# ScalarE writes the layer norm's rows, and a new order of work at the border of two layers

## The edit

ScalarE takes over the writing of `xn` for groups 2 to 7, as x times rstd plus `nmr`, where VectorE forms `nmr` = -mean times rstd. In the border the gelus of both groups come first, one table load and block 0's seeds behind them; the chunks of block 1 no longer stand behind block 0's root on VectorE. GpSimd, TensorE and ScalarE get matching orders.

```diff
+        nmr = sb("nmr", [P, 8])
 # GpSimd, head
-                for j in BEFORE:
-                    slot(n8, 0, l, j, True, False)
+                stage(n8, 0, l, 0, True)
+                stage(n8, 0, l, 1, True)
+                for c in range(4):
+                    add(n8, 0, c)
+                stage(n8, 0, l, 2, True)
+                for c in range(3):
+                    add(n8, 1, c)
+                for c in range(4):
+                    norm(n8, 0, c)
+                add(n8, 1, 3)
+                for c in range(4):
+                    norm(n8, 1, c)
 # TensorE, head
-                turn_qk(n8, 0, 0, True)
                 qk_proj(n8, 1, 3, True)
                 v_proj(n8, 1, 0)
-                turn_qk(n8, 0, 1, True)
                 if g8:
                     ff_down(g8, NG - 1)
+                turn_qk(n8, 0, 0, True)
                 v_proj(n8, 1, 1)
+                turn_qk(n8, 0, 1, True)
+                qk_proj(n8, 2, 0, True)
                 turn_qk(n8, 0, 2, True)
                 turn_qk(n8, 0, 3, True)
-                qk_proj(n8, 2, 0, True)
 # ScalarE
+            def norm_write(g8, n):
+                s = 4 * (n % 2)
+                act.wait_ge(f_rooted, g8["rooted"] + n - 1)
+                act.wait_ge(f_back, g8[1] + n - 1)
+                for q in range(4):
+                    ins = act.activation(xn[:, n % 2, q, :], PT[0][:, q * P:(q + 1) * P], ACT.Identity, bias=nmr[:, s + q:s + q + 1],
+                                         scale=rstd[:, s + q:s + q + 1])
+                ins.then_inc(f_normed, 1)
 # ScalarE, groups (last_groups likewise)
-                    for c in range(3):
-                        gelu(g8, n, c)
+                    gelu(g8, n, 0)
+                    norm_write(g8, n + 1)
+                    gelu(g8, n, 1)
+                    gelu(g8, n, 2)
                     norm_out(g8, n + 1)
 # ScalarE, head
                 if g8:
+                    norm_write(g8, NG - 1)
                     gelu(g8, LATE, 1)
                     norm_out(g8, NG - 1)
...
                 copy_v(n8, 0, 1, True)
-                load_exp_ln()
-                seeds(n8, 0)
                 square(n8, 1, 0, True)
...
                 if g8:
                     gelu(g8, NG - 1, 2)
-                    load_exp_ln()
+                load_exp_ln()
+                seeds(n8, 0)
+                square(n8, 1, 3, True)
+                copy_v(n8, 1, 0, True)
                 copy_q(n8, 0, 0, True)
-                square(n8, 1, 3, True)
+                copy_v(n8, 1, 1, True)
                 copy_q(n8, 0, 1, True)
-                copy_v(n8, 1, 0, True)
                 copy_k(n8, 0, 0)
-                copy_v(n8, 1, 1, True)
                 copy_k(n8, 0, 1)
                 seeds(n8, 1)
 # VectorE, layer_norm
+                if n > 3:
+                    dve.wait_ge(f_normed, g8[1] + n - 1)
                 norm_root(g8[NLN * 3], g8[NLN * OWN], n - 1, s, s + 4)
-                norm_write(g8, n, s)
+                r = slice(s, s + 4)
+                dve.scalar_tensor_tensor(nmr[:, r], mv[:, r, 0], -1.0, rstd[:, r], ALU.mult, ALU.mult).then_inc(f_rooted, 1)
 # VectorE, head
                 clamp(n8, 0)
-                defect(n8, 0)
-                root(n8, 0, True)
                 chunk(n8, 1, 0, True)
                 if g8:
                     gate(g8, NG - 1, 0)
+                    ff_residual(g8, LATE)
                 chunk(n8, 1, 1, True)
                 if g8:
                     gate(g8, NG - 1, 1)
-                    ff_residual(g8, LATE)
+                dve.wait_ge(clamped, n8[1] + 1)
                 sum_sq(n8, 1, 0)
                 chunk(n8, 1, 2, True)
                 if g8:
                     gate(g8, NG - 1, 2)
                 sum_sq(n8, 1, 1)
+                defect(n8, 0)
+                root(n8, 0, True)
                 chunk(n8, 1, 3, True)
```

More of the change, by code:

```diff
@@ L557, in stage_b @@
             sem("p_turned"), sem("p_copied"), sem("pv_mm"), sem("ot_copied"), sem("wo_mm"), sem("attn_added"))
-        dve_own, f_own = sem("dve_own"), sem("f_own")
+        dve_own, f_own, f_rooted = sem("dve_own"), sem("f_own"), sem("f_rooted")
         f_turned, f_normed, f_back, xnT_ready, w1_mm, gelued, gated, w2_mm, ff_added = (
@@ L581, in value @@
             return n if isinstance(n, int) else eng.snap(n)
-        BEFORE = range(-3, 0)
         LATE = NG - 2
+        NLN = NG - 1
         def up_banks(n, c):
@@ L1192, in groups @@
                 for n in range(1, LATE):
-                    for c in range(3):
-                        gelu(g8, n, c)
+                    gelu(g8, n, 0)
+                    norm_write(g8, n + 1)
+                    gelu(g8, n, 1)
+                    gelu(g8, n, 2)
                     norm_out(g8, n + 1)
             def last_groups(g8):
[L1199 to L1203, removed]
+                gelu(g8, LATE, 0)
+                norm_write(g8, NG - 1)
+                gelu(g8, LATE, 1)
+                gelu(g8, LATE, 2)
+                norm_out(g8, NG - 1)
+                for c in range(3):
+                    gelu(g8, NG - 1, c)
             def head(l, g8):
@@ L1243, in layer @@
                 g8 = counts(act, l * NG, 1, 3, 6)
+                g8["rooted"] = counts(act, l, NLN - 1)[NLN - 1]
                 rows(act, row(l, g8))
@@ L1261, in _ @@
             OWN = 12
-            NLN = NG - 1
             def linker(base):
@@ L1365, in norm_write @@
             def norm_write(g8, n, s):
-                if n > 1:
-                    dve.wait_ge(f_back, g8[1] + n - 1)
                 for q in range(4):
```

## What the kernel has to compute

```python
for i in range(DEPTH):                                  # DEPTH = 6
    x = attn_layer(shift_tokens(x), Wqkv[i], ...) + x
    x = ffn_layer(shift_tokens(x), ln_g[i], ln_b[i], W1[i], b1[i], W2[i], b2[i]) + x

def attn_layer(x, Wqkv, qs, ksc, Wo):                   # 16 heads of 64
    q, k, v = ...                                       # x @ Wqkv, split, by heads
    q, k = l2norm(q) * qs, l2norm(k) * ksc              # then rotary tables
    return local_attention(q, k, v) @ Wo                # windows of 32

def ffn_layer(x, g, bln, W1, b1, W2, b2):
    xn = (x - mu) / jnp.sqrt(var + 1e-05) * g + bln
    a, gate = jnp.split(xn @ W1 + b1, 2, -1)            # 341 each
    return a * gelu(gate) @ W2 + b2
```

## Where the time went without the edit

| | |
|---|---|
| time, median of 3 runs (lowest to highest) | 4492.45 us (4490.75 to 4495.41) |
| profiled execution: its own time, span | 4488.9 us, 4487.1 us |
| TensorE busy | 3768.0 us (84%) |
| VectorE busy | 3703.2 us (83%) |
| GpSimd busy | 2870.7 us (64%) |
| ScalarE busy | 2680.5 us (60%) |
| granted TensorE clock, mean over the span | 0.926 |

### One profiled run, no edit

The page is one execution under the profiler, slowest core; times in us unless marked ns, Lnnn a source line. Parts: engine busy times, 40 slices in busy tenths (PEclk is TensorE's granted clock), DMA queues, the critical chain, the costliest instruction groups (busy, mean ns, idle before and its releaser), DMA issues. The chain is left out here.

```text
span 4487.1 us, 106381 instructions
## 1 busy us (share of the span) xinstructions
PE 3768.0 (84%) x39477; PEld 2648.4 (59%) x39477; DVE 3703.2 (83%) x8145; ACT 2680.5 (60%) x5311; POOL 2870.7 (64%) x2901
## 2 busy tenths in 40 slices
PE   1002399999999999999999999999999995669996
PEld 1001177774777657775677747776577753447775
DVE  8987599988999889998999989998899986743334
ACT  1000288875888668885788848886588853223332
POOL 4946299974999579993899839996599930000000
PEclk7555699999999999999999999999999997879998
DMA  0010111120111111111111201111111100000000
GB/s 21 0 19 10 63 35 40 41 63 23 41 40 40 49 34 40 39 40 40 44 39 40 64 20 40 40 42 57 29 40 40 40 15 22 0 8 10 9 9 21
DMA packets 74632, 146.24 MB, mean 33 GB/s; under 512 B 24058, under 2 KB 45748, under 8 KB 72244
## 3 DMA queue, kind: packets, MB, share of 16 engines
q1 hardware_dynamic: 74164, 139.97, 10.7%
HBM read 33.44 MB, written 5.77 MB: 9 GB/s over the span
## 5 line engine op out<-in xcount | busy, mean ns | idle before, releaser
L693 POOL TENSOR_TENSOR b_qk<-b_qk,b_m 128x512 f32<-128x512 f32 x768 | 974.1, 1280 | 305.7 <-DVE b_m L1286 287.5
L700 POOL TENSOR_TENSOR b_qk<-b_qk,b_rn 128x512 f32<-128x512 f32 x768 | 776.8, 1043 | 116.2 <-DVE b_rn L1308 113.9
L776 PE MATMUL b_PQ<-b_wqkv,b_xst 128*128 128x512 f32 x1536 | 791.7, 598 | 44.7 <-POOL b_xst L688 23.7
L1283 DVE TENSOR_TENSOR b_qk<-b_PQ,b_tab 128x512 f32<-128x512 f32 x768 | 529.2, 689 | 95.9 <-ACT b_sq L1062 71.2
L1098 ACT COPY b_PTz<-b_PT 64x512 f32<-64x512 f32 x768 | 444.1, 578 | 236.0 <-PE b_PT L818 231.3
L1062 ACT ACTIVATE b_sq<-b_PQ 128x512 f32<-128x512 f32 x768 | 460.5, 600 | 162.4 <-DVE b_ss L1291 109.4
L794 PEld LDWEIGHTS b_PT<-identf,b_qk 128*128 128x128 f32 x3072 | 368.9, 141 | 310.7 <-issue 291.6
L1286 DVE TENSOR_TENSOR b_m<-b_PQ,b_tab 128x512 f32<-128x512 f32 x768 | 522.9, 681 | 0.8 <-POOL b_qk L693 0.8
L1291 DVE TENSOR_REDUCE b_ss<-b_sq 128x8 f32<-128x512 f32 x768 | 503.5, 676 | 0.2
L794 PE MATMUL b_PT<-identf,b_qk 128*128 128x128 f32 x3072 | 469.9, 276 | 0.0
L1070 ACT COPY b_qTz<-b_PT 64x512 f32<-64x512 f32 x768 | 441.2, 575 | 5.3 <-PE b_PT L794 0.6
(11 more groups left out here) (261 smaller groups left out, 7128.2 us busy)
## 6 DMA issues: line engine op xcount, KB each, us to landing
b_VS<-b_V SPq DMA_DIRECT2D x192, 384.0 KB, 3.5
b_VS<-b_V SPq DMA_DIRECT2D x192, 128.0 KB, 3.4
b_wqkv<-in_L_ffn_Wqkv_dram SPq DMA_DIRECT2D x6, 1536.0 KB, 8.2
b_tab<-in_rot_dram SPq DMA_DIRECT2D x6, 1024.0 KB, 8.6
d_w<-in_L_ffn_W_dram SPq DMA_DIRECT2D x32, 128.0 KB, 2.1
b_wo<-in_L_ffn_Wo_dram SPq DMA_DIRECT2D x6, 512.0 KB, 4.0
a_X<-in_L_attn_x_dram SPq DMA_DIRECT2D x1, 2048.0 KB, 7.5
x<-a_X SPq DMA_DIRECT2D x1, 2048.0 KB, 6.7
```

The lines of the kernel that those rows point to most:

```text
L693: pool.tensor_tensor(x, x, m2[:, c % 2, :], ALU.add).then_inc(summed, 1)
L700: pool.tensor_tensor(x, x, rn[:, j % 2, 8 * c:8 * c + 8].unsqueeze(2).broadcast_to([P, 8, DH]), ALU.mult)\
L776: pe.matmul(PQ[c % 2][:, :], xst[:, j % 2, :], wqkv[:, c * 512:(c + 1) * 512], start=True, stop=True)\
L1283: dve.tensor_tensor(qk[:, j % 2, c * 512:(c + 1) * 512].rearrange("p (h d) -> p h d", d=DH), src, ctab, ALU.mult)
```

## Measured

Change in run time: -0.41%.

| | before | after |
|---|---|---|
| time, median of 6 runs (lowest to highest) | 4491.81 us (4490.75 to 4495.41) | 4473.84 us (4470.43 to 4478.45) |
| profiled execution: its own time, span | 4488.9 us, 4487.1 us | 4473.9 us, 4472.1 us |
| VectorE, ScalarE busy | 3703.2, 2680.5 us | 3663.9, 2719.7 us |

The ratio is 0.9959, with an interval of 0.9948 to 0.997: 18.0 us less. The profiled execution of before took 4488.9 us, under its median, so the two spans differ by 15.0 us only.

What follows compares the result with a forecast made beforehand. Bounds: TensorE, full in the feed-forward groups, and GpSimd, 31.06 of 32.00 us busy in the attention rows. 3 us at five borders (15), plus 1 to 2 at the end, less about 1 in the first head: about 16 less, 4476 us, range 4466 to 4487.

Steps and rivals of the forecast that it cites:

- The steady groups hardly shorten: Feed-forward groups: TensorE is full at 31.79 of 32.00 us, so taking 1.37 us of writes from VectorE gains hardly anything.
- VectorE's lag reaches the border, 1 to 2 us: Border entry: without the 1.37 us write, less about 0.2 us for a small product, VectorE's chain starts 1 to 2 us sooner.
- Two loads go, and VectorE's wait for the first seeds, together 4 to 5 us at block 1's chunks: Border: two 1.28 us ScalarE loads and VectorE's 2.64 us wait go; with the lag, some 4 to 5 us.
- Part is given back by late seeds, and 3 us are left at each border: Border: block 0's later seeds delay norms, transposes, copies and block 1's seeds; the hand-over starts 3 us earlier at five borders.
- GpSimd's norm of block 1 is what hands over to the attention rows, and GpSimd takes over any shift: Start of attention rows: from this norm GpSimd is 31.06 of 32.00 us busy and passes on any shift, 3 us per border.
- The end of the last layer gives 1 to 2 us, the first head costs about 1: Last layer's end: 1 to 2 us of VectorE lag back; first head, without gelus: about 1 us lost by later seeds.
- The way to the other side: Borders: block 0's late norms push block 1's norm back 1 to 2 us each, time 4501; slower had chance 0.05.

## Review

### Why the prediction was right in its sum, and where its steps were off

The time was forecast at 4476 us, 16 less, and it is 4473.84 us, 18.0 less, inside the range given. The main cause is that VectorE no longer enters the border of two layers late. Before, it needed 8.83 us for a steady feed-forward group that TensorE did in 8.60, so it came to the border with its gate 2.59 us behind the start of the gelu that the gate needs; after, it is 0.92 us. With ScalarE writing the normalized rows and nothing else changed, the kernel took 4481.0 us, 11.3 less than before; with the border's new order alone it took 4486.4 us, 5.9 less. Together that is 17.2 of the 18.0 us.

Places in the border are counted below from the group start, the first `norm_out` (ScalarE's scaling) of the layer's steady groups. A block's clamp is VectorE's last step on its sums of squares, ahead of the seeds; GpSimd's norm of a block comes behind the seeds and the root.

- **The steady groups hardly shorten.** Right in the number, but not in the reading behind it. TensorE was busy for 31.79 of 32.00 us before and 32.00 after, while VectorE went from 29.49 to 27.20, and the steady groups are 8.60 us apart in both kernels, except for the last one of before, which took 9.05 in the first layer and 8.80 in the next: in the first layer, from the first to the last, the changed kernel gains 0.45 us (34.87 us from the `norm_out` at 1011.27 to that at 1046.14 before, 34.42 us after). But the 29.49 us were not those of an engine with room. VectorE was the slower one and fell behind by about 0.23 us a group, and the 0.45 us are the first of its lag that TensorE had to wait for.
- **VectorE's lag reaches the border, 1 to 2 us.** Right. From the gelu's start to the gate it takes 1.67 us less (2.59 to 0.92). With the 0.45 us that TensorE had lost already, which the step left out, block 0's clamp is 2.09 us earlier from the group start (53.74 to 51.65 us), and with the write alone all of the 2.09 us is still there at GpSimd's norm of block 1. Four writes take 1.50 us on ScalarE for 1.37 on VectorE, and in the border TensorE waits for them once, 0.36 us.
- **Two loads go, and VectorE's wait for the first seeds, together 4 to 5 us at block 1's chunks.** Too much for the order alone. Block 1's third chunk came 4.76 us earlier from the group start (1076.01 to 1072.55, with the groups starting 1.30 us later), but 2.09 of it is the lag's; with the new order alone it came 2.61 us earlier. The wait of 2.64 us, which ended at 1067.87, held the load that starts at 1065.79, so the two were not to be added. And the chunk behind the wait could not have started sooner, because its square was held up by the same load and seeds on ScalarE. Before, the square ended when the chunk began:

```profile
1067.74 0.58 ACT L1062 ACTIVATE b_sq<-b_PQ 128x512 f32<-128x512 f32 x1
```
```profile
1068.36 0.69 DVE L1283 TENSOR_TENSOR b_qk<-b_PQ,b_tab 128x512 f32<-128x512 f32 x1
```

  With two loads put back, and VectorE's chunks still free of the seeds, the changed kernel took 4483.8 us, 10.0 more: 2 us at each of five borders. So the loads are the bulk of what the order removes. That this is more than the 5.9 us of the whole order would fit the late seeds costing some of it, which is not shown: no run had the loads gone and the seeds early.
- **Part is given back by late seeds, and 3 us are left at each border.** Right in size. Block 1's clamp is 5.17 us earlier from the group start (1082.19 to 1078.32), GpSimd's norm of block 1 only 3.38 us (74.30 to 70.92 us), and between them stand ScalarE's copies and seeds: the norm waits 2.54 us. A layer takes 525.84 us instead of 529.27. That the 3 us came out so near is partly luck, since the part given back, 1.79 us, had no price of its own, while the order's share was priced too high.
- **GpSimd's norm of block 1 is what hands over to the attention rows, and GpSimd takes over any shift.** Wrong, though the sum did not suffer: in this change all engines shift together, and the rows behind the norm took 454.9 us before and after. With block 1's seeds moved ahead of three copies the norm came 2.18 us earlier, but the time was 4471.2 us, 2.6 less, where 10 to 13 would follow from the step. In the next slot ScalarE's first square of block 2 was where it had been, VectorE waited for it 2.38 us, GpSimd waited for VectorE, and 0.7 us were left; over a whole layer it was 0.37. A part of that loss may be the move's own, since the copies and block 2's second square came 0.65 us later by it. The step took GpSimd's 31.06 of 32.00 us for a lone limit; a share says who is full, not that an earlier start will be passed on.
- **The end of the last layer gives 1 to 2 us, the first head costs about 1.** The end: from GpSimd's norm at the fifth border to the last write of the layers, 511.92 us before and 509.78 after, 2.1 us. The head is open: the groups of the first layer start 1.30 us later in the changed kernel's trace, but 0.6 us of that was there when GpSimd began its work on the rotary table (522.94 and 523.55), and in the kernel with two loads put back, whose first head is that of the changed kernel, they start at 1010.64 and not at 1012.57.

The way to the other side, block 0's late norms pushing the hand-over back by 1 to 2 us a border, did not come: GpSimd's norms of block 0 start 6.01 us later from the group start (1068.37 and 1075.68, with the groups starting 1.30 us later) and still end before block 1's seeds are ready.

### What to carry to other kernels

Compare engines in a loop by how far apart their turns are, not by busy time alone: VectorE, busy for 29.49 of 32.00 us, needed 8.83 us a turn where TensorE, all but full, needed 8.60. In a loop of few turns such a lag hardly shows, but the stretch behind the loop pays it, at each pass, and taking work from the lagging engine gains there. Before an engine's wait is priced, see whether what stands behind the wait had its inputs; here the next input was late by the same load. And move one thing at a time to find what a hand-over hangs on: an earlier start of the busiest engine is worth only as much as the other engines' orders let through.

### What the runs showed of the hardware

- A table load took 1.283 us in each of its cases, and Exp's load asked for by hand makes Gelu's come back too: 22 loads in the layers before, 12 after, 22 again with the two put back. In the border a pair cost 2.0 us of the time (10.0 us at five borders), a little under its 2.57. The Trainium skill, "ScalarE: Activation LUTs", section "What ACT_TABLE_LOAD costs", gives 1283 ns, which the trace agrees with. It adds a drain of about 1380 ns to every switch; no such gap shows here (with the two loads put back, ScalarE's copy ends at 1063.05, the load runs from 1063.07 for 1.28 us, and the square starts at 1064.36), and the measurement decides.
- 128x512 took ScalarE 600 ns in Square without scale or bias from a column, 687 in Gelu with a bias column and 777 in `norm_out` with both; the functions differ too, and no run changed the columns alone. The same section of the Trainium skill gives about 93 ns for each such operand; the steps of 87 and 90 ns agree with that.
